# Moving the softmax shift between engines in a cross-attention and mixture-of-experts kernel on eight cores

## The chip, the cores and the metric

The kernel runs on all 8 cores of one Trainium2 chip, one sequence of the batch on each core, with no traffic between cores. The metric is the device time of the slowest core in microseconds; lower is better.

## The reference

```python
x = x + xattn(layernorm(x), ctx, ctx, mask, w_q, b_q, w_k, b_k, w_v, b_v, w_o, b_o)   # 16 heads of 8
x = x + moe(layernorm(x), router_w, e_bias, gate_w, up_w, down_w, shared_gate, shared_up, shared_down)
# attention
scores = einsum('bhtd,bhsd->bhts', q, k) * scale + mask
out = einsum('bhts,bhsd->bhtd', softmax(scores), v)
# moe: sigmoid scores, top 2 of 4 groups, top 4 of 16 experts
h = silu(x @ gate.T) * (x @ up.T);  y = h @ down.T       # 16 experts of 64 features and one shared of 128
```

x is (8, 256, 128) in float32, the context (8, 256, 128). On one core there are 256 queries (two tiles of 128) against 256 keys, for 16 heads.

## The kernel before

Each engine has its own queue, written out by hand, and waits on semaphores for the others. Attention is cut into 16 units (`UNITS`): a unit is two heads of one tile of 128 queries, a block of 128 x 512 scores. Four units are a quad, and `scores(q)` (L430) computes one quad into the four banks `ps_s`. The banks are used again by the next quad, so `scores(q+1)` waits for all eight maxima of quad q.

A unit goes through five stages:

- `maxima(u)` on VectorE (L887), once for each head: adds the mask, writes the scores to `sco` in SBUF and their row maximum to `mx`.
- shift: subtracts the maximum from the scores, in place. `SHIFT_ON` (L49) says by a letter for each unit who does it: P is GpSimd (L304, one instruction for both heads), A is ScalarE (L697, one for each head, and it takes the maximum minus the score, so that the exp has a scale of -1), D is VectorE (L895), S is ScalarE for the first head and GpSimd for the second.
- `turn(u)` on TensorE (L446): four transposes into one of two banks `ps_t`. It waits for the shift and for the exps of unit u - 2.
- `exps(u)` on ScalarE (L707): one exp of 512 columns, or two of 256 where the heads of a unit were shifted on different engines.
- `weigh(q, n)` on TensorE (L461): weighs the values for half a quad, into `ps_o`; the values have a column of ones, which gives the sum.

After a quad, `keep_o(q)` on ScalarE (L713) copies the weighed values to `o_raw`, `turn_o(q)` on TensorE (L476) turns them, and `over_sums(q)` on VectorE (L908, L910) divides by the sums. `turn_back(t)` (L482) and `project_o(t)` (L486) make a tile of the output, `residual(t)` (L919) adds it to x.

Meanwhile the weights of the expert layers are split in two halves for the f32r matmuls: `high_weights(p)` on ScalarE (L726) and `low_weights(p)` on GpSimd (L322), for parts p = 0 to 4, of 256 columns for part 0 and 512 for the others. `gate_up(i)` on TensorE (L522 to L526) needs both halves of its part.

The second layer norm follows (`variance2`, `centre2` L937, `rsqrt2` on GpSimd L310), then `keep_x2(0)` on ScalarE (L721), a table load (L666), tanh (L731) and `routing(t, step)` on VectorE: some thirteen short dependent steps (L964 to L1004) with other pieces between them. GpSimd's queue before goes: shifts 0, 1, 2, `low_weights(0)`, shifts 4, 6, `low_weights(1)`, 8, 10, `low_weights(2)`, 12, 14, `low_weights(3)`, `rsqrt2(0)`, `low_weights(4)`, `rsqrt2(1)`.

Of the kernel before, what the change touches and what calls it, by code (L numbers as in the profile page):

```python
# [16 lines left out]
B, S, D = 8, 256, 128  # L17
H, HD = 16, 8
E, I = 16, 64
P = 128  # L20
# [23 lines left out]
UNITS = TT * PAIRS  # L44
QUADS = UNITS // PER_QUAD

HEADS_ON = {"P": {"P": (0, 1)}, "A": {"A": (0, 1)}, "D": {"D": (0, 1)}, "S": {"A": (0,), "P": (1,)}, "T": {"D": (0,), "P": (1,)},
            "U": {"A": (0,), "D": (1,)}}
SHIFT_ON = "SPPDPAPDPAPDPAPD"  # L49

ROUTED_PART = 2 * P
PARTS = 1 + E * I // ROUTED_PART
# [73 lines left out]
def build(nc, x, front, middle, w_gate_up, w_down, out):  # L126
# [5 lines left out]
    with es:  # L132
# [3 lines left out]
        def sem(name):  # L136
            return es.enter_context(nc.semaphore(name))
# [90 lines left out]
        queries_laid, queries_ready = sems("queries_laid", 3), sems("queries_ready", 3)  # L228
        v_done, v_ready = sem("v_done"), sem("v_ready")
        scores_done, maxed = sem("scores_done"), sem("maxed")  # L230
        shifted = {"P": sem("shifted_pool"), "A": sem("shifted_act"), "D": sem("shifted_dve")}
        turned, exps_done = sem("turned"), sem("exps_done")
        weighted, o_kept, o_turned = sem("weighted"), sem("o_kept"), sem("o_turned")
        den_ready, o_ready = sem("den_ready"), sem("o_ready")
# [45 lines left out]
        @block.gpsimd  # L280
        def _(pool):
            nc.gpsimd.memset(zeros[:], 0.0).then_inc(zeros_ready, 1)  # L282
            nc.gpsimd.memset(ident[:], 0.0).then_inc(pool_const, 1)
            pool.wait_ge(pool_const, 1)
            nc.gpsimd.affine_select(out=ident[:], in_=ident[:], compare_op=ALU.not_equal, fill=1.0, base=0,
                                    pattern=[[-1, P]], channel_multiplier=1).then_inc(ident_ready, 1)
            nc.gpsimd.memset(neg_half[:], -0.5).then_inc(pool_const, 1)

            for part, others in (("k_high", K_LOW), ("k_low", K_HIGH), ("q_high", Q_LOW), ("q_low", Q_HIGH)):
                nc.gpsimd.memset(copies_of(part)[:, :, others, :].bitcast(f32), 0.0).then_inc(lay_zeroed, 1)  # L290
            nc.gpsimd.memset(v_ext[:], 0.0).then_inc(pool_const, 1)
            pool.wait_ge(pool_const, 3)

            nc.gpsimd.memset(v_ext[:, :, :, HD:HD + 1], 1.0).then_inc(v_zeroed, 1)


            pool.wait_ge(ln1_step, 2 * TT + 1)
            nc.gpsimd.tensor_tensor(rstd1[:], var1[:], neg_half[:], ALU.pow).then_inc(rstd1_ready, 1)

            def shift(u):  # L300
                heads = shifted_heads("P", u)
                at = slice(heads[0], heads[-1] + 1)
                pool.wait_ge(maxed, maxed_before(u, heads[-1]))
                nc.gpsimd.tensor_tensor(sco[:, u, at], sco[:, u, at], mx[:, u, at].unsqueeze(2).to_broadcast([P, len(heads), S]),  # L304
                                        ALU.subtract).then_inc(shifted["P"], 1)

            def rsqrt2(t):

                pool.wait_ge(ln2_step[t], 3)
                nc.gpsimd.tensor_tensor(rstd2[:, t:t + 1], var2[:, t:t + 1], neg_half[:, t:t + 1], ALU.pow)\  # L310
                    .then_inc(rstd2_ready, 1)


            pool.wait_ge(mid_loaded, 16)
            nc.gpsimd.tensor_tensor(x_bias[:], x_in[:], b_o.unsqueeze(1).to_broadcast([P, TT, D]), ALU.add)\
                .then_inc(x_bias_ready, 1)

            def low_weights(p):

                pool.wait_ge(weights_high, p + 1)  # L320
                cols = gate_up_of(p)
                nc.gpsimd.tensor_tensor(gate_up_low[:, cols], gate_up_t[:, cols], gate_up_high[:, cols].bitcast(f32),  # L322
                                        ALU.subtract).then_inc(weights_low, 1)

            def weigh_hidden(i):

                t, p = divmod(i, PARTS)
                pool.wait_ge(hid_ready, i + 1)
                pool.wait_ge(route_step[t], WEIGHT_STEPS)
                nc.gpsimd.tensor_tensor(by_expert(hid_w, t, p), by_expert(hid, t, p), weights_of(t, p), ALU.mult)\  # L330
                    .then_inc(hid_weighted[i], 1)


            shift(0)
            shift(1)
            shift(2)
            low_weights(0)
            shift(4)
            shift(6)
            low_weights(1)  # L340
            shift(8)
            shift(10)
            low_weights(2)
            shift(12)
            shift(14)
            low_weights(3)
            rsqrt2(0)
            low_weights(4)
            rsqrt2(1)
            weigh_hidden(2)  # L350
            weigh_hidden(3)
            weigh_hidden(7)
            weigh_hidden(8)

        @block.tensor
        def _(pe):
# [77 lines left out]
            def turn(u):  # L434
                for engine in HEADS_ON[SHIFT_ON[u]]:
                    pe.wait_ge(shifted[engine], shifted_before(engine, u))
                if u < 2:

                    pe.wait_ge(keys_ready[u], 1)
                else:  # L440

                    pe.wait_ge(exps_done, u - 1)
                for n in range(2):
                    for k in range(TT):
                        at = (n * TT + k) * P
                        last = nc.tensor.transpose(ps_t[u % 2][:, at:at + P], sco[:, u, n, k * P:(k + 1) * P], ident[:])  # L446
                last.then_inc(turned, 1)
# [18 lines left out]
            def turn_o(q):  # L466
                t = q // 2
                pe.wait_ge(o_kept, q + 1)
                if q == 2:

                    pe.wait_ge(maxed, maxed_quads(QUADS))
                if q % 2 == 1:

                    pe.wait_ge(o_ready, q)
                for n in range(2):
                    last = nc.tensor.transpose(ps_chain[t][:, n * P:(n + 1) * P], o_raw[:, q, n, :], ident[:])  # L476
                last.then_inc(o_turned, 1)
# [114 lines left out]
            weigh(0, 0)  # L592
            weigh(0, 1)
            turn(4)
            turn(5)
            scores(2)
            turn_o(0)
            turn(6)
            turn(7)
            weigh(1, 0)  # L600
            weigh(1, 1)
            turn(8)
            turn(9)
            scores(3)
            turn_o(1)
            turn(10)
            turn(11)
            turn_back(0)
# [49 lines left out]
        def _(act):  # L658
# [28 lines left out]
            def keep_queries(n):  # L687
                t, groups = QUERY_PARTS[n]
                act.wait_ge(queries_laid[n], 1)
                nc.scalar.copy(q_pack[:, groups.start:groups.stop, t * P:(t + 1) * P],  # L690
                               ps_queries[n].rearrange("p (g s) -> p g s", s=P)).then_inc(queries_ready[n], 1)
# [9 lines left out]
            def exps(u):  # L701
                act.wait_ge(turned, u + 1)
                mine = len(shifted_heads("A", u))

                for at, sign in ((slice(0, mine), -1.0), (slice(mine, 2), 1.0)):
                    if at.start < at.stop:
                        last = nc.scalar.activation(prob[:, u, at].rearrange("p n k s -> p (n k s)"),  # L707
                                                    ps_t[u % 2][:, at.start * S:at.stop * S], ACT.Exp, scale=sign)
                last.then_inc(exps_done, 1)
# [48 lines left out]
            keep_keys(1)  # L758
            keep_queries(1)
            exps(0)  # L760
            keep_queries(2)
            exps(1)
            high_weights(0)
            exps(2)
            exps(3)
            shift(5)
            high_weights(1)
            keep_o(0)
            exps(4)
            exps(5)  # L770
            high_weights(2)
            exps(6)
            exps(7)
            shift(9)
            keep_o(1)
            exps(8)
            exps(9)
            high_weights(3)
            exps(10)
            exps(11)  # L780
            keep_o_t(0)
            shift(13)
            keep_o(2)
            exps(12)
            exps(13)
            high_weights(4)
# [29 lines left out]
        def _(dve):  # L816
# [62 lines left out]
            def maxima(u):  # L879
# [6 lines left out]
                for m, r in enumerate(rows):  # L886
                    nc.vector.tensor_tensor_reduce(  # L887
                        out=sco[:, u, m, :], in0=ps_s[r][:, n * S:(n + 1) * S], in1=mask_sb[:, t, :], scale=1.0,
                        scalar=LOWEST, op0=ALU.add, op1=ALU.max, accum_out=mx[:, u, m:m + 1]).then_inc(maxed, 1)

            def shift(u):
                heads = shifted_heads("D", u)
                at = slice(heads[0], heads[-1] + 1)
                dve.wait_ge(maxed, maxed_before(u, heads[-1]))
                nc.vector.tensor_tensor(sco[:, u, at], sco[:, u, at], mx[:, u, at].unsqueeze(2).to_broadcast([P, len(heads), S]),  # L895
                                        ALU.subtract).then_inc(shifted["D"], 1)

            def keep_last_o():

# [171 lines left out]
            maxima(1)  # L1071
            maxima(2)
            maxima(3)
            shift(3)
            values()
            half_bias()
            maxima(4)
            maxima(5)
            maxima(6)
            maxima(7)  # L1080
            shift(7)
            over_sums(0)
            maxima(8)
            maxima(9)
            maxima(10)
            maxima(11)
            shift(11)
            over_sums(1)
            maxima(12)
            maxima(13)  # L1090
            maxima(14)
            residual(0)
            maxima(15)
            shift(15)
            variance2(0, 0)
            variance2(0, 1)
            centre2(0)
# [103 lines left out]
```

## Time and profile before

| | |
|---|---|
| median of three runs | 50.56 us (50.26 to 50.92) |
| profiled execution | 50.16 us |
| its span on the slowest core (core 4) | 48.3 us |
| other cores' spans | 47.9 to 48.2 us |
| busy share of the span: TensorE, VectorE, ScalarE, GpSimd | 86%, 76%, 61%, 50% |
| chain that ended last: TensorE, ScalarE, VectorE, issue, GpSimd | 52%, 16%, 13%, 6%, 6% |
| HBM read | 2.70 MB |

All four compute engines are used throughout. The attention rounds lie between about 10 and 30 us, routing and experts behind them. A share over the span says little here; what counts is which queue is late in which round. In rows of the timeline the time of one piece can overlap that of the next, as the engines are pipelined, so the distance between two starts is often shorter than the duration shown.

### The profile page before, as it was taken

To read this page: it belongs to the slowest core of one execution; us is meant where nothing else is said; L and a number is where in the kernel's file an instruction comes from. 1 tells how busy PE (TensorE), PEld (TensorE's weight loads), DVE (VectorE), ACT (ScalarE), POOL (GpSimd) and SP (SyncE) were. 2 spreads that over 40 slices of the span, in tenths; PEclk is the share of its full clock that TensorE was granted. 3 is DMA by queue.
4 is the path that set the end of the run, shared out by engine and by line. 5 is a ranking of instruction groups with operands and counts; after the bars stand their busy time and mean duration, and the time that the engine had idled before them with its cause. 6 is when DMAs were issued, how large, how long until landed. Compare 5 with 4: busy or idle time off the path is not lost.

```text
span 48.3 us, 1161 instructions; the slowest of 8 cores (47.9 to 48.3 us)
## 1 busy us (share of the span) xinstructions
PE 41.8 (86%) x385; PEld 31.8 (66%) x385; DVE 36.7 (76%) x173; ACT 29.6 (61%) x71; POOL 24.0 (50%) x36
## 2 busy tenths in 40 slices
PE   2999998995999899899989799999979999979500
PEld 1334538773978488567858568968678889959400
DVE  1799743639999999999999994499996898891200
ACT  3800256508589999998995999754489193275000
POOL 3990602305974979879987989200445000730000
PEclk9999999999999999999999999999999999999997
DMA  0399899998200000000000000000000000001020
GB/s 0 102 235 99 166 243 315 300 342 329 107 0 7 14 0 0 0 0 0 0 14 0 0 0 0 0 7 0 0 0 0 0 0 14 0 0 54 0 59 3
DMA packets 1158, 2.91 MB, mean 60 GB/s; under 512 B 128, under 2 KB 512, under 8 KB 1152
## 3 DMA queue, kind: packets, MB, share of 16 engines
q1 hardware_dynamic: 1152, 2.84, 21.2%
q8 instruction: 3, 0.05, 0.4%
q14 instruction: 3, 0.02, 0.2%
HBM read 2.70 MB, written 0.13 MB: 59 GB/s over the span
## 4 chain that ended last, share of the span: by engine, by line
PE 52%; ACT 16%; DVE 13%; issue 6%; POOL 6%; DVEq 0%; ACTq 0%; POOLq 0%
PE ps_s L361 10%; PE ps_t L446 8%; ACT prob L707 8%; POOL sco L304 4%; PE ps_s L561 4%; PE ps_c L561 4%; PE ps_s L430 3%; PE ps_s L366 2%; DVE sco L887 2%; PE ps_o L546 2%; PE ps_s L526 2%; PE ps_c L394 2%; PE ps_t L546 2%; PE ps_s L522 2%; ACT gate_up_high L726 2%
## 5 line engine op out<-in xcount | busy, mean ns | idle before, releaser
L887 DVE CUSTOM_DVE_ANT_0 sco<-ps_s,mid_sb 128x256 f32<-128x256 f32 x32 | 11.4, 417 | 0.8 <-PE ps_s L430 0.8
L304 POOL TENSOR_TENSOR sco<-sco,mx 128x512 f32<-128x512 f32 (+1 forms) x9 | 8.9, 994 | 4.0 <-DVE mx L887 3.9
L446 PE MATMUL ps_t<-ident,sco 128*128 128x128 f32 x64 | 8.9, 277 | 1.2 <-ACT sco L697 0.7
L707 ACT ACTIVATE prob<-ps_t 128x512 f32<-128x512 f32 (+1 forms) x17 | 9.0, 571 | 1.2 <-PE ps_t L446 1.0
L446 PEld LDWEIGHTS ps_t<-ident,sco 128*128 128x128 f32 x64 | 7.0, 141 | 2.4 <-POOL sco L304 1.2
L322 POOL TENSOR_TENSOR gate_up_low<-gate_up_t,gate_up_high 128x512 fp32r<-128x512 f32 (+1 forms) x5 | 7.2, 1443 | 0.9 <-ACT gate_up_high L726 0.9
L361 PE MATMUL ps_s<-zeros 128*128 128x512 bf16 (+1 forms) x14 | 5.4, 550 | 0.9 <-POOL zeros L282 0.9
L461 PE MATMUL ps_o<-prob,v_ext 128*32 128x128 f32 x128 | 4.9, 278 | 0.3 <-ACT prob L707 0.3
L330 POOL TENSOR_TENSOR hid_w<-hid,e_w 128x256 f32<-128x256 f32 x4 | 2.6, 672 | 5.1 <-DVE hid L1017 5.1
L738 ACT ACTIVATE g_act<-ps_s,rstd 128x256 f32<-128x256 f32 (+1 forms) x8 | 3.5, 451 | 2.1 <-PE ps_s L526 2.1
L697 ACT ACTIVATE sco<-sco,mx 128x256 f32<-128x256 f32 x7 | 3.3, 509 | 1.8 <-DVE mx L887 1.8
L461 PEld LDWEIGHTS ps_o<-prob,v_ext 128*32 128x32 f32 x128 | 3.0, 109 | 1.6 <-ACT prob L707 0.9
L361 PEld LDWEIGHTS ps_s<-zeros 128*128 128x128 bf16 x14 | 1.9, 142 | 3.3 <-issue 2.2
L895 DVE TENSOR_TENSOR sco<-sco,mx 128x512 f32<-128x512 f32 x4 | 3.9, 972 | 0.1
L522 PE MATMUL ps_s<-gate_up_high,x_high 128*128 128x512 f32 (+1 forms) x9 | 3.6, 398 | 0.0
L526 PE MATMUL ps_s<-gate_up_high,x_low 128*128 128x512 f32 (+1 forms) x9 | 3.2, 357 | 0.0
L310 POOL TENSOR_TENSOR rstd<-var,neg_half 128x1 f32<-128x1 f32 x2 | 1.1, 553 | 4.1 <-DVE var L931 4.1
L523 PE MATMUL ps_s<-gate_up_low,x_high 128*128 128x512 f32 (+1 forms) x9 | 3.1, 341 | 0.0
L726 ACT CAST gate_up_high<-gate_up_t 128x512 fp32r<-128x512 f32 (+1 forms) x5 | 2.9, 575 | 0.0
L887 DVE DVE_READ_ACCUMULATOR2_ANT mx<- 128x1 f32 x32 | 2.6, 81 | 0.0
L561 PEld LDWEIGHTS ps_c<-down_t,hid_t 128*128 128x128 f32 x18 | 2.4, 191 | 0.2
L561 PE MATMUL ps_s<-down_t,hid_t 128*128 128x128 f32 x18 | 2.5, 275 | 0.0
(163 smaller groups left out, 92.4 us busy)
## 6 DMA issues: line engine op xcount, KB each, us to landing
gate_up_t<-w_gate_up SPq DMA_DIRECT2D x1, 768.0 KB, 9.3
down_t<-w_down SPq DMA_DIRECT2D x1, 576.0 KB, 10.3
mid_sb<-middle SPq DMA_DIRECT2D x1, 528.0 KB, 6.5
gate_up_t<-w_gate_up SPq DMA_DIRECT2D x1, 384.0 KB, 7.7
front_sb<-front SPq DMA_DIRECT2D x1, 257.0 KB, 4.1
x_in<-x SPq DMA_DIRECT2D x1, 128.0 KB, 2.2
out<-y_sb SPq DMA_DIRECT2D x2, 64.0 KB, 1.8
```

What stands on the lines that cost most here:

```text
L304: nc.gpsimd.tensor_tensor(sco[:, u, at], sco[:, u, at], mx[:, u, at].unsqueeze(2).to_broadcast([P, len(heads), S]), ALU.subtract).then_inc ...
L322: nc.gpsimd.tensor_tensor(gate_up_low[:, cols], gate_up_t[:, cols], gate_up_high[:, cols].bitcast(f32), ALU.subtract).then_inc(weights_low, 1)
L361: nc.tensor.matmul(bank[:, 0:cols], zeros[:].to_broadcast([P, P]), zeros[:].to_broadcast([P, cols]), start=True, stop=True)
L446: last = nc.tensor.transpose(ps_t[u % 2][:, at:at + P], sco[:, u, n, k * P:(k + 1) * P], ident[:])
L461: last = nc.tensor.matmul(ps_o[r * ROWS:(r + 1) * ROWS, n * P:(n + 1) * P], v_ext[:, k, g * PER_QUAD + r, :], prob[:, first + r // 2, r % ...
L522: nc.tensor.matmul(out, x2_high[:, t, :], gate_up_high[:, cols], start=True, stop=False)
L526: last = nc.tensor.matmul(out, x2_low[:, t, :], gate_up_high[:, cols], start=False, stop=True)
L561: last = nc.tensor.matmul(ps_down[t][min(p, 1)], hid_t[:, t, c, :], down_t[:, c, :], start=(c < 2), stop=(c == 0 or c == NC - 1))
L707: last = nc.scalar.activation(prob[:, u, at].rearrange("p n k s -> p (n k s)"), ps_t[u % 2][:, at.start * S:at.stop * S], ACT.Exp, scale=sign)
L726: nc.scalar.copy(gate_up_high[:, cols], gate_up_t[:, cols]).then_inc(weights_high, 1)
L887: nc.vector.tensor_tensor_reduce(out=sco[:, u, m, :], in0=ps_s[r][:, n * S:(n + 1) * S], in1=mask_sb[:, t, :], scale=1.0, scalar=LOWEST, o ...
L895: nc.vector.tensor_tensor(sco[:, u, at], sco[:, u, at], mx[:, u, at].unsqueeze(2).to_broadcast([P, len(heads), S]), ALU.subtract).then_inc ...
```

## The change

VectorE's shifts are gone. GpSimd shifts units 1, 3, 4, 5, 7, 8, 9, 11, 12, 13, ScalarE units 2, 6, 10, 14, and they share units 0 and 15. In GpSimd's queue the low halves of parts 1 to 4 now stand behind the last shift. In ScalarE's queue the shift of unit 2 stands behind `exps(0)`, the shifts of units 6, 10 and 14 stand about where those of 5, 9 and 13 stood, and `high_weights` of parts 2 and 3 a little later. On TensorE `turn_o(0)` and `turn_o(1)` stand ahead of the second turn and the scores of the next quad, not behind them.

```diff
-HEADS_ON = {"P": {"P": (0, 1)}, "A": {"A": (0, 1)}, "D": {"D": (0, 1)}, "S": {"A": (0,), "P": (1,)}, "T": {"D": (0,), "P": (1,)},
-            "U": {"A": (0,), "D": (1,)}}
-SHIFT_ON = "SPPDPAPDPAPDPAPD"
+HEADS_ON = {"P": {"P": (0, 1)}, "A": {"A": (0, 1)}, "S": {"A": (0,), "P": (1,)}}
+SHIFT_ON = "SPAPPPAPPPAPPPAS"
@@ GpSimd
             shift(0)
             shift(1)
-            shift(2)
+            shift(3)
             low_weights(0)
             shift(4)
-            shift(6)
+            shift(5)
+            shift(7)
+            shift(8)
+            shift(9)
+            shift(11)
+            shift(12)
+            shift(13)
+            shift(15)
             low_weights(1)
-            shift(8)
-            shift(10)
+            rsqrt2(0)
             low_weights(2)
-            shift(12)
-            shift(14)
             low_weights(3)
-            rsqrt2(0)
             low_weights(4)
             rsqrt2(1)
@@ TensorE
             turn(4)
+            turn_o(0)
             turn(5)
             scores(2)
-            turn_o(0)
             turn(6)
             turn(7)
             weigh(1, 0)
             weigh(1, 1)
             turn(8)
+            turn_o(1)
             turn(9)
             scores(3)
-            turn_o(1)
@@ ScalarE
             exps(0)
+            shift(2)
             keep_queries(2)
             exps(1)
             high_weights(0)
             exps(2)
             exps(3)
-            shift(5)
             high_weights(1)
+            shift(6)
             keep_o(0)
             exps(4)
             exps(5)
-            high_weights(2)
             exps(6)
             exps(7)
-            shift(9)
+            high_weights(2)
+            shift(10)
             keep_o(1)
             exps(8)
             exps(9)
-            high_weights(3)
             exps(10)
             exps(11)
             keep_o_t(0)
-            shift(13)
+            high_weights(3)
+            shift(14)
             keep_o(2)
+            shift(15)
             exps(12)
             exps(13)
             high_weights(4)
@@ VectorE (its shift function and these calls)
             maxima(3)
-            shift(3)
             values()
...
             maxima(7)
-            shift(7)
             over_sums(0)
...
             maxima(11)
-            shift(11)
             over_sums(1)
...
             maxima(15)
-            shift(15)
             variance2(0, 0)
```

## Rows read from the trace of the kernel before

**Rows 1.** The view of cores, the slowest: span, mean granted TensorE clock.

```profile
core 4: 48.3 us, clock 0.993
```

**Rows 2.** Chain that ended last, 9 to 17 us: start, us, engine, tile, line.

```profile
9.92 0.53 PE ps_s L430 x8
...
10.58 0.42 DVE sco L887
...
14.75 0.30 ACT gate_up_high L726
...
15.12 0.74 POOL gate_up_low L322
...
15.89 1.05 POOL sco L304
```

**Rows 3.** The same chain, 29 to 32 us.

```profile
29.29 0.16 ACT x_high L721
...
29.47 0.41 ACT L666
...
31.16 0.17 DVE sig L964
```

**Rows 4.** Timeline of ScalarE: start, us, engine, line, operation, out<-in, count [idle before].

```profile
12.82 0.66 ACT L707 ACTIVATE prob<-ps_t 128x256 f32<-128x256 f32 x2 [0.51 <-PE ps_t L446]
13.66 0.59 ACT L690 CAST q_pack<-ps_c 128x512 fp32r<-128x512 f32 x1 [0.19 <-PE ps_c L394]
...
20.47 0.91 ACT L697 ACTIVATE sco<-sco,mx 128x256 f32<-128x256 f32 x2
21.28 0.35 ACT L713 COPY o_raw<-ps_o 128x256 f32<-128x256 f32 x1
...
26.63 1.09 ACT L707 ACTIVATE prob<-ps_t 128x512 f32<-128x512 f32 x2 [0.18 <-PE ps_t L446]
```

**Rows 5.** Timeline of TensorE, rounds 1 to 3 and `gate_up(4)`.

```profile
18.02 0.51 PE L430 MATMUL ps_s<-k_pack,q_pack 32*128 32x256 f32 x8
18.46 0.44 PE L476 MATMUL ps_c<-ident,o_raw 128*128 128x128 f32 x2
18.74 1.04 PE L446 MATMUL ps_t<-ident,sco 128*128 128x128 f32 x8
...
22.30 0.51 PE L430 MATMUL ps_s<-k_pack,q_pack 32*128 32x256 f32 x8
...
33.76 0.39 PE L522 MATMUL ps_s<-gate_up_high,x_high 128*128 128x512 f32 x1
```

**Rows 6.** Timeline of VectorE, round 2 and the second layer norm.

```profile
19.32 0.41 DVE L887 CUSTOM_DVE_ANT_0 sco<-ps_s,mid_sb 128x256 f32<-128x256 f32 x1
...
22.07 0.08 DVE L887 DVE_READ_ACCUMULATOR2_ANT mx<- 128x1 f32 x1
22.19 0.94 DVE L895 TENSOR_TENSOR sco<-sco,mx 128x512 f32<-128x512 f32 x1
...
23.60 0.41 DVE L887 CUSTOM_DVE_ANT_0 sco<-ps_s,mid_sb 128x256 f32<-128x256 f32 x1
...
27.86 0.77 DVE L937 TENSOR_SCALAR xc<-x,mv 128x128 f32<-128x128 f32 x1
...
29.69 0.14 DVE L941 TENSOR_SCALAR rstd_half<-rstd 128x1 f32<-128x1 f32 x1
...
34.04 0.28 DVE L937 TENSOR_SCALAR xc<-x,mv 128x128 f32<-128x128 f32 x1
```

**Rows 7.** Timeline of GpSimd, round 2 to the last low half.

```profile
21.55 1.04 POOL L304 TENSOR_TENSOR sco<-sco,mx 128x512 f32<-128x512 f32 x1 [0.34 <-DVE mx L887]
22.55 1.73 POOL L322 TENSOR_TENSOR gate_up_low<-gate_up_t,gate_up_high 128x512 fp32r<-128x512 f32 x1
...
26.82 1.73 POOL L322 TENSOR_TENSOR gate_up_low<-gate_up_t,gate_up_high 128x512 fp32r<-128x512 f32 x1
28.77 0.56 POOL L310 TENSOR_TENSOR rstd<-var,neg_half 128x1 f32<-128x1 f32 x1 [0.22 <-DVE var L931]
29.30 1.27 POOL L322 TENSOR_TENSOR gate_up_low<-gate_up_t,gate_up_high 128x512 fp32r<-128x512 f32 x1
```

More of the change, by code:

```diff
@@ L230, in build @@
         scores_done, maxed = sem("scores_done"), sem("maxed")
-        shifted = {"P": sem("shifted_pool"), "A": sem("shifted_act"), "D": sem("shifted_dve")}
+        shifted = {"P": sem("shifted_pool"), "A": sem("shifted_act")}
         turned, exps_done = sem("turned"), sem("exps_done")
@@ L889, in maxima @@
                         scalar=LOWEST, op0=ALU.add, op1=ALU.max, accum_out=mx[:, u, m:m + 1]).then_inc(maxed, 1)
[L891 to L896, printed above, removed]
             def keep_last_o():
```

## The prediction

> **What bounds the kernel now.** The profiled core has a span of 48.3 us [rows 1] and its execution took 50.16 us, so 1.9 us lie outside the span; the three runs have a median of 50.56. I read the chain of waits first. Up to 9.9 us it is loads, projections and filler matmuls, which the change leaves alone. From there the chain goes scores, first maximum, and then ScalarE's `high_weights(0)` at 14.75, GpSimd's `low_weights(0)` at 15.12 and its shift of unit 4 at 15.89 [rows 2]. So the first place where the edit meets the chain is a ScalarE piece that holds GpSimd's queue. Later the chain runs through ScalarE's last exps, `keep_x2(0)`, the table load at 29.47 and, behind tanh, VectorE's routing from 31.16 [rows 3].
>
> Next the timelines. In a round (four units) VectorE runs eight maxima in 2.83 us (19.32 to the end of the last read at 22.15), then its own shift, 0.94, then `over_sums`, and starts the next eight at 23.60: a period of 4.28 [rows 6]. TensorE starts scores at 18.02 and 22.30, also 4.28 apart [rows 5]. The first scores start at 9.92 and the first maximum at 10.58, 0.66 later [rows 2]; this is what scores cost VectorE when it has nothing else to do. In rounds 1 and 2 it has: shift and `over_sums`.
>
> **What leaves VectorE.** Four shifts go. Each lay on VectorE's own row between the last maximum and `over_sums`. The row at 22.19 lasts 0.94, and ends at 23.13, which is 0.54 behind the end (22.59) of GpSimd's shift of 21.55 [rows 6, 7]: VectorE's shift waited for GpSimd's to end and then ran 0.54. GpSimd's low half that began at 22.55 in turn lasts 1.73 where the last one, at 29.30, lasts 1.27 [rows 7]. So the two engines shut each other out, and 0.46 of GpSimd's row is VectorE's shift. That gain is real: low halves next to no VectorE shift should cost 1.27. The moved `turn_o` lets `over_sums` run while scores are computed, so the best that VectorE could do is 2.83 + 0.66 = 3.5 per round in place of 4.28. Whether it does is for the other queues to say.
>
> **Step 1, round 1: scores(2) come 1.0 later.** ScalarE now shifts unit 2 between `exps(0)` and `keep_queries(2)`. Two heads cost 0.81 (20.47 to 21.28); `exps(0)` ends at 13.48 and the next piece waited until 13.66, so 0.2 is hidden and `high_weights(0)` comes 0.6 later [rows 4], at 15.35. `low_weights(0)` follows at 15.7, unit 4 at 16.5 (before 15.89), done at 17.5. Before, ScalarE shifted unit 5 beside it; now GpSimd does so behind it, 1.04 more: 18.55. TensorE's queue has `turn(5)` (0.5) ahead of scores(2), so these start at 19.05 and not at 18.02 [rows 5]. VectorE gets its first maximum at 19.05 + 0.66 = 19.7. Before it was 19.32, since shift and `over_sums` stood there: the 1.0 costs only 0.4 on VectorE.
>
> **Step 2, round 2: the loop gets longer, 4.85.** Call m the start of a round's maxima. Unit 10 has its maxima at m + 2.14 (2.83 less one unit of 0.69). ScalarE shifts it (0.05 to start, 0.81), and only then comes `keep_o(1)`, 0.36 [rows 4]. The moved `turn_o(1)` waits for it, and behind it in TensorE's queue stand `turn(9)` and scores(3): 0.05, 0.28 for `turn_o` (18.46 to 18.74, [rows 5]), 0.5 for the turn, 0.66 for the scores. Sum 2.14 + 0.05 + 0.81 + 0.36 + 0.05 + 0.28 + 0.5 + 0.66 = 4.85. GpSimd's way is shorter: units 8 and 9 from m + 0.84, two shifts of 1.04, turn and scores, m + 4.1. So the next round starts at 24.5 (before 23.60): +0.9. Moving `turn_o` back would not help much, as `over_sums` would then follow the scores: 2.92 + 0.54 + 0.5 + 0.3 + 0.45 = 4.7.
>
> **Step 3, the exit.** Unit 14's shift, `keep_o(2)` and the new head of unit 15 now stand ahead of `exps(12)` on ScalarE: m + 2.19 + 0.81 + 0.27 + 0.42 = m + 3.69 = 28.2; before it was 26.63 [rows 4], m + 3.03. From there to `keep_x2(0)` (26.63 to 29.29, [rows 3, 4]) all is ScalarE's own work, 2.66, with 0.12 more as unit 15's exp becomes two pieces (unit 0's two took 0.66, [rows 4], a pair of whole ones 1.09). `keep_x2(0)`, the table load and tanh come at +1.7. With tighter handoffs (scores to maxima 0.5, `keep_o` 0.27) the same sum gives +1.3. I take +1.5. ScalarE has three heads more to shift, 1.2 us, and this is where they show.
>
> **Step 4, GpSimd's low halves.** They were spread through the rounds; now four follow the last shift. Unit 15's last maximum is at m + 2.83 + 0.2 (the residual piece) = 27.4, its head on GpSimd 0.6 (half of 1.04 and a start): 28.0. Then 4 x 1.27, `rsqrt2(0)` 0.55 [rows 7] and 0.14 for VectorE's centring piece: the last ends at about 33.8. TensorE needs it for `gate_up(4)`, which was at 33.76 [rows 5] and is now at 35.3: hidden by 1.5. If the exit were not late, that cover would be gone and it would cost 0 to 0.2. `rsqrt2(0)` ends by 29.9, tanh needs it at 32.4.
>
> But VectorE's routing starts now inside the last low half. What a low half does to it: the centring piece at 27.86 took 0.77 and ended at 28.63, just after GpSimd's low half of 26.82 (ending 28.55); the same piece of tile 1, at 34.04 beside an idle GpSimd, took 0.28 [rows 6, 7]. A piece on one column, at 29.69 within the last low half, took 0.14 and lost nothing [rows 6]. The routing pieces (sc, pair_max, best_two, g_pad ...) read two tensors of SBUF, as the shift did, but are 4 to 16 columns wide; before shows none of them beside GpSimd. Lower bound 0. Upper bound: sig at 32.65 waits until 33.8, 1.15. If sc slips in between two low halves, as VectorE's shifts did between two GpSimd pieces, pair_max at 33.2 waits: 0.6 to 0.7. In kind they are nearest to the shift, so I take 0.8. This part of the chain is dense VectorE work, and `over_sums(3)`, behind sc in VectorE's queue, holds `turn_back(1)` and `gate_up(2)` on TensorE; nothing hides it.
>
> The Trainium skill (page "SBUF — State Buffer", section "Who interferes with whom") speaks against this change: a VectorE instruction with two SBUF inputs is fully blocked by a GpSimd instruction that reads SBUF, and one with a single input outside the two-port modes is not. By that rule sc and all behind it would wait for the last low half; by the one-column row alone nothing would be lost. The shift and centring rows agree with it; no row here shows it for narrow pieces.
>
> **Sum.** 1.5 + 0.8 = 2.3 on the profiled 50.16 is 52.5; on the median, 0.4 higher, it is 52.9. I say 52.7. Behind 35.3 us the chain is TensorE's own work and moves as a block.
>
> **The rivals.** (a) The forecast, late exit with routing blocked: 52.2 to 53.6, the top being 1.7 + 1.15 on the median and some. Chance 0.45. (b) Late exit, narrow pieces not blocked: 1.3 to 1.7, so 51.5 to 52.2. The one-column row speaks for it. Chance 0.23. (c) Within 2%: `keep_o` is through before the shift's result matters, the loop goes by GpSimd (4.1), the delay of step 1 (0.4) is partly won back, and ScalarE's three heads fill its idle time; 50.3 to 51.4, say 50.9. Against it stands the written order of ScalarE's queue. Chance 0.2. (d) Faster: VectorE was the bound, and what it sheds is gained. At GpSimd's 4.1 per round two rounds give only 0.35; at VectorE's 3.5 they give 1.6 and 49.0. It decides if GpSimd delivers units 5 and 9 by m + 2.3; at 1.04 per shift it has unit 9 at m + 2.92. Chance 0.12.
>
> 2% is about what a measurement of this kernel can tell from no change. Slower by over 2% (above 51.57) is (a) and (b), 0.68; same 0.2; faster 0.12. The range 50.8 to 53.6 leaves out (d), the faster half of (c), and little above. The likeliest case's own range is 52.2 to 53.6.
>
> **What the changed profile would show.** Step 1: `high_weights(0)` near 15.3, scores(2) near 19. Step 2: 4.6 to 4.9 between first maxima of rounds 2 and 3, TensorE's wait ahead of `turn_o(1)` ended by ScalarE's o_raw, VectorE idle between rounds. Step 3: table load at 30.8 to 31.2. Step 4: low halves of 1.27; a piece of the first routing steps of 0.5 us or more that ends where a low half ends. I am wrong if the rounds keep 4.3 or less, or if the table load stays near 29.5; in step 4 alone if all routing pieces last 0.17 beside a low half.

## The result, and the profile of the changed kernel

The changed kernel is slower: ratio 1.044 to the kernel before, with an interval of 1.038 to 1.050. On the median of 50.42 us that the kernel before has beside it, this is 52.6 us. The forecast was 52.7, in a range of 50.8 to 53.6.

The profiled execution was a slow one, as core 5 began its attention 1.5 us after core 3 (first maximum at 12.00 and 10.54); the ratio rests on the two fast ones, 52.43 and 52.51 us, and not on the plain median of 53.2. I read core 3, the longest of the die that ran evenly. The view of cores:

```profile
core 3: 50.3 us, clock 1.000
...
core 5: 51.8 us, clock 1.000
```

Its chain that ended last (start, us, engine, tile, line), from the exp of unit 0 to the routing:

```profile
12.78 0.66 ACT prob L709 x2
13.45 0.79 ACT sco L699 x2
14.23 0.47 ACT q_pack L692
14.71 0.50 ACT prob L709
15.21 0.29 ACT gate_up_high L728
...
17.12 0.81 ACT sco L699 x2
17.93 0.27 ACT o_raw L715
...
18.24 0.44 PE ps_c L478 x2
18.67 0.44 PE ps_t L448 x4
19.11 0.44 PE ps_s L432 x7
...
21.76 0.81 ACT sco L699 x2
22.57 0.27 ACT o_raw L715
...
22.88 0.44 PE ps_c L478 x2
...
30.84 0.41 ACT L668
...
32.53 1.28 DVE sig L961
...
48.00 0.35 DVE y_sb L1057
```

Before, this stretch went back and forth between four engines, with GpSimd's pieces of [rows 2] in it. Now it is ScalarE's queue: shift of unit 2 (13.45), exps, `high_weights`, shift of unit 6 (17.12), `keep_o(0)` (17.93), and only then `turn_o(0)` at 18.24 with `turn(5)` and scores(2) behind it. Round 2 repeats it at 21.76 to 22.88. VectorE is no longer in the chain until routing, where one piece of 128 x 16 takes 1.28 us.

VectorE's timeline, the pieces that answer to [rows 6]:

```profile
13.64 0.90 DVE L948 TENSOR_SCALAR be_half<-mid_sb 128x16 f32<-128x16 f32 x1
...
19.60 0.42 DVE L891 CUSTOM_DVE_ANT_0 sco<-ps_s,mid_sb 128x256 f32<-128x256 f32 x1 [0.42 <-PE ps_s L432]
...
23.36 0.21 DVE L905 RECIPROCAL den<-ps_c 128x8 f32<-128x8 f32 x1 [0.91 <-PE ps_c L478]
23.60 0.23 DVE L907 TENSOR_TENSOR o_sb<-ps_c,den 128x64 f32<-128x64 f32 x1
24.25 0.42 DVE L891 CUSTOM_DVE_ANT_0 sco<-ps_s,mid_sb 128x256 f32<-128x256 f32 x1 [0.42 <-PE ps_s L432]
...
32.53 1.28 DVE L961 TENSOR_SCALAR sig<-r_tanh 128x16 f32<-128x16 f32 x1 [0.68 <-ACT r_tanh L733]
33.72 0.16 DVE L962 SCALAR_TENSOR_TENSOR sc<-r_tanh,be_half 128x16 f32<-128x16 f32 x1
```

And GpSimd's, which answers to [rows 7]:

```profile
16.27 3.04 POOL L303 TENSOR_TENSOR sco<-sco,mx 128x512 f32<-128x512 f32 x3
20.46 3.10 POOL L303 TENSOR_TENSOR sco<-sco,mx 128x512 f32<-128x512 f32 x3 [1.15 <-DVE mx L891]
...
28.27 1.28 POOL L321 TENSOR_TENSOR gate_up_low<-gate_up_t,gate_up_high 128x512 fp32r<-128x512 f32 x1
29.50 0.56 POOL L309 TENSOR_TENSOR rstd<-var,neg_half 128x1 f32<-128x1 f32 x1
30.02 3.75 POOL L321 TENSOR_TENSOR gate_up_low<-gate_up_t,gate_up_high 128x512 fp32r<-128x512 f32 x3
```

TensorE's timeline, which answers to [rows 5]:

```profile
19.04 0.51 PE L432 MATMUL ps_s<-k_pack,q_pack 32*128 32x256 f32 x8
...
22.88 0.44 PE L478 MATMUL ps_c<-ident,o_raw 128*128 128x128 f32 x2 [0.34 <-ACT o_raw L715]
...
23.69 0.51 PE L432 MATMUL ps_s<-k_pack,q_pack 32*128 32x256 f32 x8
```

What the reader is to see: VectorE's rounds start at 19.60 and 24.25, 4.65 apart, where they were 4.28 apart; the time that the shift took is now idle time (0.91 and 0.42 in round 2). The last three low halves end at 30.02 + 3.75 = 33.77, and the sig piece that began at 32.53 ends at 33.81. The table load comes at 30.84, 1.37 later than at 29.47 [rows 3]. The last piece of the chain is at 48.00. The kernel before had it here:

```profile
45.54 0.35 DVE y_sb L1060
```

So the work as a whole ends 2.46 later: 1.37 for the late exit of attention and 1.1 for sig. The ratio says 2.2 and the spans 2.0 (48.3 and 50.3), since 2.41 us followed the end of the last piece before and 1.95 follow it now. All kernels made from the changed one show 1.9 to 2.2 us there, those made from the kernel before 2.4 to 2.7. Why this last stretch, in which the output is stored, became shorter stays open.

### The profile page after: what moved, and what is told of

Its sections match the earlier page's. It is cut to its first block, busy times and chain, and to the rows that moved or that the text cites. A ratio compares the mean times of both kernels' runs of the same rounds, so it can differ in the third digit from the quotient of the medians.

```text
span 51.8 us, 1164 instructions; the slowest of 8 cores (50.0 to 51.8 us)
## 1 busy us (share of the span) xinstructions
PE 43.6 (84%) x385; PEld 32.6 (63%) x385; DVE 34.7 (67%) x169; ACT 30.7 (59%) x75; POOL 25.1 (48%) x39
## 4 chain that ended last, share of the span: by engine, by line
PE 38%; ACT 31%; DVE 11%; DMA 9%; issue 5%; SPq 1%; DVEq 0%; ACTq 0%
ACT prob L709 13%; DMA front_sb<-front 9%; ACT sco L699 8%; PE ps_t L448 5%; ACT gate_up_high L728 5%; PE ps_s L563 3%; PE ps_c L563 3%; PE ps_s L432 3%; DVE sig L961 2%; PE ps_s L368 2%; PE ps_s L409 2%; PE ps_o L548 2%; PE ps_s L528 2%; PE ps_t L548 2%; PE ps_c L478 2%
## 5 line engine op out<-in xcount | busy, mean ns | idle before, releaser
L303 POOL TENSOR_TENSOR sco<-sco,mx 128x512 f32<-128x512 f32 (+1 forms) x12 | 11.5, 968 | 7.2 <-DVE mx L891 7.1
L709 ACT ACTIVATE prob<-ps_t 128x512 f32<-128x512 f32 (+1 forms) x18 | 9.5, 559 | 2.3 <-PE ps_t L448 2.3
L448 PE MATMUL ps_t<-ident,sco 128*128 128x128 f32 x64 | 9.6, 280 | 1.5 <-ACT prob L709 0.8
L321 POOL TENSOR_TENSOR gate_up_low<-gate_up_t,gate_up_high 128x512 fp32r<-128x512 f32 (+1 forms) x5 | 5.8, 1166 | 1.1 <-ACT gate_up_high L728 1.1
L699 ACT ACTIVATE sco<-sco,mx 128x256 f32<-128x256 f32 x10 | 4.7, 517 | 1.6 <-DVE mx L891 1.6
```

The lines of the kernel that those rows point to most:

```text
L699: last = nc.scalar.activation(sco[:, u, n, :], sco[:, u, n, :], ACT.Identity, bias=mx[:, u, n:n + 1], scale=-1.0)
```

## The experiments

The profiled cores start their attention up to 1 us apart from run to run, as the loads land. So I compare starts counted from the first maximum of round 0 (m0), each read from the slowest core of one profiled execution (core 3 for the changed kernel). Of every run: the ratio to the kernel before, VectorE's first maxima of rounds 2 and 3, and the starts of scores(3) on TensorE, of the table load and of the last piece.

| kernel | ratio (95%) | round 2 | round 3 | scores(3) | table load | last piece |
|---|---|---|---|---|---|---|
| before | 1 | 8.74 | 13.02 | 11.72 | 18.89 | 34.96 |
| changed | 1.044 (1.038 to 1.050) | 9.06 | 13.71 | 13.15 | 20.30 | 37.46 |
| low_between | 1.016 (1.005 to 1.027) | 9.06 | 13.70 | 13.14 | 20.30 | 36.35 |
| before_low_late | 1.018 (1.012 to 1.025) | 8.74 | 13.01 | 11.72 | 18.88 | 36.09 |
| sc_first | one run | 9.06 | 13.71 | 13.15 | 20.30 | 37.47 |
| before_turn_o | 1.011 (1.005 to 1.018) | 8.70 | 12.91 | 12.35 | 19.49 | 35.61 |
| turn_o_back | 1.055 (1.051 to 1.060) | 9.71 | 14.54 | 13.24 | 20.73 | 37.96 |
| lb_turn_o_back | 1.032 (1.024 to 1.040) | 9.70 | 14.52 | 13.22 | 20.71 | 36.78 |
| lb_keep_o | 1.013 (1.006 to 1.020) | 8.97 | 13.20 | 12.64 | 19.89 | 35.96 |
| lb_high0 | 1.026 (1.021 to 1.032) | 9.37 | 14.01 | 13.46 | 20.61 | 36.67 |
| lb_both | 1.017 (1.007 to 1.026) | 8.92 | 13.24 | 12.68 | 19.96 | 36.01 |
| lb_both_15p | 1.019 (1.003 to 1.036) | 8.93 | 13.25 | 12.69 | 19.76 | 35.83 |
| ko_2p | 1.006 (1.002 to 1.010) | 8.48 | 12.81 | 12.25 | 19.52 | 35.59 |
| ko_2p_15p | 1.001 (0.996 to 1.005) | 8.48 | 12.81 | 12.25 | 19.32 | 35.39 |

The last three columns say where the time goes. From the table load to the last piece it is 16.05 to 16.12 us in every kernel whose routing pieces do not wait, and 17.16 to 17.23 in the four where one does. From the start of scores(3) to the table load it is 7.14 to 7.17 us in seven kernels, the one before and the changed one among them: what their table loads are late, their scores(3) were late already. VectorE's first maximum of round 3 is a poorer mark. In the kernel before it came 1.30 behind the start of scores(3), since VectorE was still at its shift and `over_sums`; in the changed kernel it comes 0.56 behind.

My theory had two parts: the exit of attention is late since ScalarE's and GpSimd's queues hold TensorE's, and routing waits for the late low halves. The rival to the second was that the late low halves are hidden.

**The low halves taken out of routing's way.**

```diff
 shift(7)
+low_weights(1)
 shift(8)
 shift(9)
 shift(11)
+low_weights(2)
 shift(12)
 shift(13)
 shift(15)
-low_weights(1)
+low_weights(3)
 rsqrt2(0)
-low_weights(2)
-low_weights(3)
 low_weights(4)
```

> The changed kernel, with GpSimd's low halves of parts 1 and 2 put back between the rounds (behind the shifts of units 7 and 11), part 3 behind the last shift and part 4 behind rsqrt2(0). Theory (routing is blocked by the late low halves): the last low half ends near 31.3, ahead of tanh at 32.2, so sig lasts 0.17 in place of 1.28 and all behind it comes 1.1 to 1.2 earlier: 1.1 us less than the changed kernel, ratio to before about 1.02; first maxima of rounds 2 and 3 stay near 19.6 and 24.3. Rival (the late exit of attention is the whole cost, VectorE's wait is an artefact or is taken up by slack): no change, ratio 1.04.

Measured 1.016 in place of 1.044, with rounds and table load where they were. VectorE and GpSimd:

```profile
32.25 0.18 DVE L961 TENSOR_SCALAR sig<-r_tanh 128x16 f32<-128x16 f32 x1 [0.68 <-ACT r_tanh L733]
...
20.22 3.06 POOL L303 TENSOR_TENSOR sco<-sco,mx 128x512 f32<-128x512 f32 x3
23.24 1.28 POOL L321 TENSOR_TENSOR gate_up_low<-gate_up_t,gate_up_high 128x512 fp32r<-128x512 f32 x1
```

sig takes 0.18 again. GpSimd's idle time between the rounds (1.15 at 20.46 above) holds a low half, and the attention stage does not notice. So the place of the low halves is worth 1.11 us at the last piece (37.46 to 36.35; 2.8% by the ratios, whose intervals are wide), and the other 1.39 is the late exit.

**The same part alone on the kernel before.**

```diff
-low_weights(1)
 shift(8)
 shift(10)
-low_weights(2)
 shift(12)
 shift(14)
-low_weights(3)
+low_weights(1)
 rsqrt2(0)
+low_weights(2)
+low_weights(3)
 low_weights(4)
```

> The kernel before, with one part of the change: low halves of parts 1 to 4 behind GpSimd's last shift. Theory: four low halves and rsqrt2(0) end near 33.0, routing's sig at 31.2 waits for them, 1.7 to 1.9 us more than before, ratio about 1.035. Rival (late low halves are hidden by TensorE's own lateness in the changed kernel only, or cost nothing): ratio 1.00 to 1.01.

It costs 1.8%, 0.9 us by the ratio and 1.13 at the last piece, and not the 1.7 to 1.9 us that I wrote down. VectorE and GpSimd show why:

```profile
31.23 0.69 DVE L964 TENSOR_SCALAR sig<-r_tanh 128x16 f32<-128x16 f32 x1 [0.63 <-ACT r_tanh L731]
31.84 0.16 DVE L965 SCALAR_TENSOR_TENSOR sc<-r_tanh,be_half 128x16 f32<-128x16 f32 x1
...
32.30 0.88 DVE L969 TENSOR_TENSOR pair_max<-sc 128x8 f32<-128x8 f32 x1
...
29.38 3.77 POOL L322 TENSOR_TENSOR gate_up_low<-gate_up_t,gate_up_high 128x512 fp32r<-128x512 f32 x3
```

The three low halves end at 33.15. sig does not wait for all of them, only for the one that is running, and slips in at its end (31.92); sc goes through with it, and three pieces later pair_max waits for the last one. Two waits, about 0.5 and 0.7 us: a piece of VectorE pays the rest of GpSimd's running instruction, not its queue. pair_max reads two tensors and is 8 columns wide, so narrow pieces wait as well as wide ones.

**Which piece waits.**

```diff
-tensor_scalar(sig[:, t, :], r_tanh[:, t, :], 0.5, 0.5, ...)
 scalar_tensor_tensor(out=sc[:, t, :], in0=r_tanh[:, t, :], scalar=0.5, in1=be_half[:], ...)
+tensor_scalar(sig[:, t, :], r_tanh[:, t, :], 0.5, 0.5, ...)
```

> The changed kernel, with the two pieces of routing's first step swapped: sc (two tensors of SBUF as input, 16 columns) ahead of sig (one such input, 16 columns). Theory (any narrow piece that needs the port which GpSimd holds waits; pair_max of before_low_late, with two inputs, lasted 0.88): sc now lasts about 1.2 and sig 0.17, the time is that of the changed kernel. Rival (only the piece with one input, run in a faster mode, waits, and sc does not): sc 0.17 and sig 1.1.

```profile
32.87 1.27 DVE L961 SCALAR_TENSOR_TENSOR sc<-r_tanh,be_half 128x16 f32<-128x16 f32 x1 [0.68 <-ACT r_tanh L733]
34.07 0.16 DVE L963 TENSOR_SCALAR sig<-r_tanh 128x16 f32<-128x16 f32 x1
```

Whichever of the two comes first waits; the low halves of this run end at 34.12. Its one run took 52.84 us. The Trainium skill (page "SBUF — State Buffer", section "Who interferes with whom") lets a VectorE instruction with two SBUF inputs, and a `tensor_scalar` in its two-port mode, be blocked for the whole of a GpSimd instruction that reads SBUF. The sc of 1.27 agrees with it, and so does the sig of 1.28 in the changed kernel if it ran in that mode, which no trace here shows.

**Turning the weighed values early, on either kernel.** The first diff is on the kernel before, the second takes it out of the changed one (shown for quad 0; quad 1 the same).

```diff
 turn(4)
+turn_o(0)
 turn(5)
 scores(2)
-turn_o(0)
```

> The kernel before, with one part of the change: turn_o(0) and turn_o(1) ahead of the second turn and the scores. VectorE still has four shifts. Theory: VectorE's row of a round is 2.83 + 0.94 + 0.45 of 4.28, so at most 0.1 per round can be gained, and turn_o waits for keep_o: 0.2 less to 0.3 more, ratio 0.995 to 1.005. Rival (turning the weighed values early is what lengthens the rounds): 0.5 per round, ratio 1.02.

```diff
 turn(4)
-turn_o(0)
 turn(5)
 scores(2)
+turn_o(0)
```

> The changed kernel, with turn_o(0) and turn_o(1) put back behind the scores. Theory: scores(3) start near 23.05 in place of 23.69, but over_sums then follows them, so VectorE's first maximum of round 3 stays at 24.2 to 24.3: no difference within 0.2 us to the changed kernel. Rival (the wait of turn_o for keep_o is the loop's cost): round 3 starts 0.6 earlier, 0.6 to 1.2 us less.

Neither came out as expected. On the kernel before it costs 1.1%, where I had bounded it at 0.5%. I had worked out VectorE's row alone, and there rounds 2 and 3 do start a little earlier (8.70, 12.91). TensorE's queue is what gets later: `turn_o(0)` waits there for ScalarE's copy, and holds `turn(5)` and scores(2), which start 0.70 later (8.14 from m0, before 7.44); scores(3) start 0.63 later and the table load 0.60. The row of `turn_o(0)`, scores(3) and the table load:

```profile
17.79 0.44 PE L476 MATMUL ps_c<-ident,o_raw 128*128 128x128 f32 x2 [0.29 <-ACT o_raw L713]
...
22.80 0.51 PE L430 MATMUL ps_s<-k_pack,q_pack 32*128 32x256 f32 x8
...
29.94 1.28 ACT L666 ACT_TABLE_LOAD   x1
```

This is the rival's direction (turning early lengthens the rounds), but all of it falls in round 1, not 0.5 in each. Near the exit the chain of this kernel goes through VectorE's shift of unit 15, with GpSimd's low half beside it:

```profile
26.77 1.65 DVE sco L895
...
26.60 1.27 POOL L322 TENSOR_TENSOR gate_up_low<-gate_up_t,gate_up_high 128x512 fp32r<-128x512 f32 x1
```

In the kernel before this shift stood ahead of the low half of 26.82 [rows 7]:

```profile
26.66 0.74 DVE L895 TENSOR_TENSOR sco<-sco,mx 128x512 f32<-128x512 f32 x1
```

Counted from m0 the shift came 0.24 later than before, as VectorE's residual piece had waited for TensorE, and the low half 0.09 earlier; that turned the order of the two around, and the shift waited, 1.65 in place of 0.74. It cost little here: from scores(3) to the table load this kernel takes 7.14 us, the one before 7.17, and from there to the last piece 16.12 and 16.07.

In the changed kernel the move is worth 1.2%, 0.50 at the last piece. Without it scores(2) start as early (8.41, with it 8.50) and scores(3) 0.09 later, but `over_sums` (0.21 and 0.22) behind `turn_o` behind scores then keeps VectorE from its first maximum: round 2 starts 0.65 later, and the loop is 4.83 in place of 4.65. I had expected scores(3) near 23.05; they started at 23.78. The chain of turn_o_back shows what holds TensorE in round 1 when `turn_o(0)` does not:

```profile
15.20 0.30 ACT gate_up_high L728
...
15.57 0.74 POOL gate_up_low L321
16.31 2.01 POOL sco L303 x2
...
18.36 0.66 PE ps_t L448 x4
19.02 0.44 PE ps_s L432 x8
```

It is GpSimd's shifts of units 4 and 5 behind `low_weights(0)`, within 0.1 us of the way through ScalarE's queue and `turn_o(0)`.

**The shifts without the other two parts.** low_between with `turn_o` put back; the cut is against the changed kernel.

```diff
 shift(7)
+low_weights(1)
 shift(8)
...
-turn_o(0)
 turn(5)
 scores(2)
+turn_o(0)
```

> low_between, with turn_o(0) and turn_o(1) put back behind the scores: of the change's three parts only the shifts are left. Theory (the parts add: turn_o early gains 0.5 to 0.7 where VectorE is idle between rounds, and the low halves' cost of 1.2 is a thing of its own): 0.5 more than low_between, ratio to before 1.025 to 1.03. Rival (the gain of turn_o hangs on the late low halves): ratio 1.016.

1.032, a little above the 1.025 to 1.030 written down, with rounds at 9.70 and 14.52 as in turn_o_back. So moving the shifts to GpSimd and ScalarE, together with `high_weights` of parts 2 and 3, which was not tried apart, costs 3.2%, 1.82 us at the last piece. Turning early takes 0.43 to 0.50 off it there, and the late low halves put 1.11 to 1.18 on.

**What holds the rounds.** All further runs start from low_between. First, `keep_o` ahead of ScalarE's shift:

```diff
 high_weights(1)
-shift(6)
 keep_o(0)
+shift(6)
...
 high_weights(2)
-shift(10)
 keep_o(1)
+shift(10)
```

> low_between, with keep_o(0) and keep_o(1) ahead of ScalarE's shifts of units 6 and 10. Theory (turn_o(1) waits for keep_o(1) behind shift(10), and holds turn(9) and scores(3)): the loop from first maximum to first maximum goes from 4.65 to about 4.1, now by GpSimd's units 8 and 9, and the end comes 0.5 earlier than low_between, ratio to before about 1.005. The shift of unit 5 still holds scores(2), so round 2 starts as before at 19.3. Rival (GpSimd's shifts hold the loop): no change, ratio 1.016.

The loop goes from 4.64 to 4.23, near the 4.1 forecast, and round 3 starts 0.5 earlier. What holds it then is not GpSimd's unit 9, as I had written: that is shifted by about 22.4, and the chain goes through the exps of units 6 and 7, the weighing behind them, `turn(8)`, `turn_o(1)` and `turn(9)` at 22.62. Round 2 starts only 0.09 earlier, and there the chain goes through GpSimd (`low_weights(0)` at 15.41, units 4 and 5 from 16.14, `turn(5)` at 18.19), as in turn_o_back. The table load is 0.41 earlier and the last piece 0.39; the ratios, 1.016 and 1.013, are too wide to show it. Second, `high_weights(0)` early:

```diff
 exps(0)
+high_weights(0)
 shift(2)
 keep_queries(2)
 exps(1)
-high_weights(0)
```

> low_between, with high_weights(0) directly behind exps(0) on ScalarE, ahead of shift(2). Theory (round 1 is held by low_weights(0) ahead of units 4 and 5 in GpSimd's queue): low_weights(0) starts at 14.5 and unit 4 at 15.4 in place of 16.0 to 16.3, scores(2) and the first maximum of round 2 come 0.6 earlier, loop unchanged at 4.65, end 0.6 earlier than low_between, ratio about 1.003. Rival (ScalarE's extra work of 1.2 us, wherever it stands, sets the exit): no change, ratio 1.016.

GpSimd did get unit 4 earlier, as intended, and round 2 started 0.3 later, not 0.6 earlier: ratio 1.026. Its ScalarE and GpSimd:

```profile
13.69 0.92 ACT L699 ACTIVATE sco<-sco,mx 128x256 f32<-128x256 f32 x2
...
18.20 0.36 ACT L715 COPY o_raw<-ps_o 128x256 f32<-128x256 f32 x1
...
15.46 3.11 POOL L303 TENSOR_TENSOR sco<-sco,mx 128x512 f32<-128x512 f32 x3 [0.20 <-DVE mx L891]
```

Units 4 and 5 are shifted by about 17.6, and TensorE still waits for the o_raw copy of 18.20, as `turn_o(0)` stands ahead of `turn(5)`. A piece put early into ScalarE's queue makes `exps(1)`, `turn(3)` and all behind late. So relieving GpSimd alone gains nothing, since ScalarE's way to scores(2) was level with GpSimd's and got longer by this edit. Both edits together:

> low_between with both edits (keep_o first, high_weights(0) first). Theory: the two add, 1.1 us less than low_between, ratio to before 0.99 to 0.997. Rival (behind the first of the two another queue takes over at once, ScalarE's total work): not more than either alone, ratio 1.003.

1.017, and a table load at 19.96: they do not add, and the gain is about that of lb_keep_o alone (19.89). Round 1 now goes through `exps(1)`, `turn(3)`, `exps(3)` and the weighing, `turn(4)`, `turn_o(0)` and `turn(5)` behind them on TensorE. And with unit 15 on GpSimd (`SHIFT_ON` ending in P, no `shift(15)` on ScalarE):

> lb_both, with unit 15 shifted wholly by GpSimd. Theory (at the exit all is ScalarE's own work, so a head less to shift, 0.42, and one exp of 512 in place of two, 0.12, come off): table load 0.3 to 0.5 earlier than in lb_both if unit 15's shift on GpSimd is in time, ratio 0.982 to 0.99. Rival (GpSimd's last shift and low_weights(3) behind it become late): no gain, or VectorE's routing is blocked again.

Table load 0.20 earlier, where I expected 0.3 to 0.5; the ratio (1.019, interval 1.003 to 1.036) can't tell it from lb_both. ScalarE then waited 0.16 for TensorE ahead of `exps(12)`.

**ScalarE's queue made shorter.** If that queue is the limit, taking `shift(2)` out of it should do what lb_high0 did not. lb_keep_o with:

```diff
-SHIFT_ON = "SPAPPPAPPPAPPPAS"
+SHIFT_ON = "SPPPPPAPPPAPPPAS"
@@ GpSimd
 shift(1)
+shift(2)
 shift(3)
@@ ScalarE
 exps(0)
-shift(2)
 keep_queries(2)
```

> lb_keep_o, with unit 2 shifted by GpSimd (ahead of unit 3) and no shift(2) on ScalarE. Theory (ScalarE's queue, 0.81 longer by shift(2), reaches keep_o(0) late, and turn_o(0) and turn(5) wait for it): first maximum of round 2 and the table load come 0.5 earlier than in lb_keep_o, ratio to before about 1.003. Rival (GpSimd's units 4 and 5 hold round 1 just as much; with unit 2 added GpSimd starts unit 4 no earlier than 15.9): 0.1 or nothing gained, ratio 1.01.

Round 2 starts 0.49 earlier (8.48) and the table load 0.37; the ratio falls to 1.006. This does not tell the two queues apart, since without `shift(2)` ScalarE reaches `high_weights(0)` earlier too, and GpSimd its `low_weights(0)` 0.50 earlier. The chain in round 1 goes through GpSimd's first shifts and `turn(3)`:

```profile
12.24 3.05 POOL sco L303 x3
...
15.34 0.67 PE ps_t L449 x4
```

Last, unit 15 on GpSimd as well (no `shift(15)` on ScalarE, `SHIFT_ON` ending in P):

> ko_2p, with unit 15 shifted wholly by GpSimd. Theory: a further 0.2 as between lb_both and lb_both_15p in the trace (table load 20.0 to 19.8 behind the first maximum), ratio 0.998 to 1.002, so at best level with the kernel before. Rival: GpSimd's longer last shift makes turn(15) or the low halves late, ratio as ko_2p or above.

Table load 0.20 earlier again, ratio 1.001 (0.996 to 1.005): level with the kernel before. Rounds 2 and 3 start 0.26 and 0.21 earlier than there, but the table load and the last piece come 0.43 later; the times are level as 2.05 us follow the last piece in place of 2.41. The rounds mislead here: scores(3) start 0.53 later than in the kernel before (12.25 and 11.72), and from there to the table load this kernel takes 7.07 us, 0.10 less. No version that I ran beats the kernel before.

## Why the prediction was right, and where not

The time, the sign and the case (late exit and blocked routing) were right. The steps behind them were right in part:

- **What leaves VectorE.** Low halves cost 1.28 with no VectorE shift beside them, as read from [rows 7], and the shed time became idle time: right. Only two of the four shifts stood ahead of `over_sums`; those of units 3 and 15 stood ahead of `values()` and `variance2`. Nothing in the sum hung on it.
- **Step 1.** Right in its numbers: `high_weights(0)` at 15.21 on the chain (15.35 forecast), scores(2) at 19.04 (19.05), first maximum at 19.60 (19.7). The way it gave, `low_weights(0)` and units 4 and 5 on GpSimd, is one of two that are level: turn_o_back and lb_keep_o have it in their chains. The chain of the changed kernel goes through the other, ScalarE's queue to `keep_o(0)` and the moved `turn_o(0)`. I had worked out that wait for round 2 and not done so for round 1; that the number held all the same was luck.
- **Step 2.** The path is the one forecast (lb_keep_o: loop 4.64 to 4.23), 4.65 in place of 4.85. Two terms were too large: `keep_o` holds ScalarE 0.27 and not 0.36, and scores start 0.56 ahead of the first maximum (23.69, 24.25) and not 0.66. One term was not in the sum: `high_weights(2)`, which the change had put ahead of `shift(10)`, ends at 21.77, when unit 10's maxima (done at 21.75) would have let the shift begin; it cost nothing by a hair. That moving `turn_o` back would not help was right, but I put its loop at 4.7; it was 4.83, and 0.65 in round 1 was not in my sum.
- **Step 3.** The table load came 1.37 later; 1.3 to 1.7 forecast, 1.5 taken. But the reason given, that ScalarE's three more heads show here, did not hold. From scores(3) to the table load the changed kernel takes 7.15 us, the one before 7.17. From `exps(10)` on ScalarE took 0.20 longer, as its waits for TensorE (0.38 and 0.18) filled up, and it had started 0.22 sooner behind scores(3). What is late is scores(3), by 1.43 from m0: 1.06 of it from round 1, 0.37 from round 2. I counted from VectorE's first maxima, which hid 0.7 of step 1 and gave it back as a late exit in step 3, so that the sum came out.
- **Step 4.** The low halves ended at 33.77 (33.8 forecast), and no `gate_up` waited for them. The wait was 1.1, near the upper bound, where I took 0.8. sig itself waited, as it arrived at 32.53, just after the last low half had begun. I had weighed sc and pair_max for having two inputs and sig for less; when a piece arrives within GpSimd's running one decides how much is paid, which before_low_late shows with 0.5 and 0.7.
- **Sum.** 1.4 + 1.1 = 2.5 at the last piece against 1.5 + 0.8 = 2.3: one term too large, one too small. The ratio gives 2.2, as the stretch behind the last piece, which was in no sum, became 0.46 shorter. That 52.7 came so near 52.6 is partly luck.
- **The rivals.** (b), that narrow pieces are not blocked, is refuted by low_between and sc_first. (c) had the exit right, that ScalarE's more heads would fill its idle time, and the loop wrong (4.65, not 4.1). (d), that VectorE was the bound, is refuted by the idle time of 0.91 and 0.42 that stands where its shift was.

Two things stay open: why the stretch behind the last piece is shorter in every kernel made from the changed one, and what the moved `high_weights(2)` and `high_weights(3)` do by themselves.

## What to carry to other kernels

Taking work off a busy engine gains nothing where another engine's in-order queue releases the next round: follow each queue to the piece that it releases late, and do it for every round, as two queues can be level, and then relieving one shows nothing. Measure a round from the piece that opens it (here scores on TensorE), not from the first piece of an engine that may still be busy. Where one engine's pieces can wait for another's, look at what each late piece of the one will run beside on the other; a narrow piece on the critical path pays the rest of a long one, and the idle time between rounds is the place for the long ones. The same edit (turning early) cost 1.1% in one kernel and gave 1.2% in the other, so judge a part in the kernel that it goes into.

## What was not expected of the hardware

A VectorE piece of 128 x 16 (sig) took 1.28 us beside a GpSimd low half, and 0.18 without it. A piece with a single SBUF input waited as one with two did (sig 1.28, be_half 0.90 at 13.64, both `tensor_scalar`; sc 1.27), while one on a single column took 0.14 [rows 6]. VectorE gets in between two GpSimd instructions that follow each other without a gap (sig in before_low_late, 0.69), so a train of three does not block for its whole length. And which of two pieces comes first matters: the same VectorE shift took 0.74 where it came 0.16 ahead of a low half and 1.65 where it came 0.17 behind one.
